# 8-head attentions: rows of value parts padded from 195 to 224 columns

### What does this kernel compute?

```python
Wh = jnp.einsum('nd,hdo->hno', x, W)
f1 = jnp.einsum('hno,ho->hn', Wh, a1)
f2 = jnp.einsum('hno,ho->hn', Wh, a2)
e = jax.nn.leaky_relu(f1[:, :, None] + f2[:, None, :], negative_slope=0.2)
e = jnp.where(adj[None, :, :] > 0, e, NEG_INF)
attention = jax.nn.softmax(e, axis=-1)
h_prime = jnp.einsum('hnm,hmo->hno', attention, Wh)
...
x = _layernorm(x + h_prime_of_all_heads)      # layer 2 with elu around h_prime
```

### What was edited?

A row of value parts takes 224 columns (448 bytes) in SBUF and in the DRAM copy, instead of 195 (390 bytes). GpSimd sets columns 195 to 223 to zero once per layer and buffer; the matmuls still read 195 columns, and the stores to DRAM wait for the zeros. The tiles that are allocated behind `parts` in SBUF move by 6032 bytes per partition.

```diff
--- before.py
+++ after.py
@@ -45,6 +45,9 @@
 B_SHIFT = 30.0
 U_SHIFT = 60.0
 R_TOP = 45.0
+
+
+PART_ROW = 224
 
 
 MARK = 64.0
@@ -133,7 +136,7 @@
         self.x = dram("x_scratch", [NP, D])
         self.h = dram("h_scratch", [NP, D])
         self.rows = dram("r_scratch", [8, NP])
-        self.parts = nc.dram_tensor("parts_scratch", [8, P, T * 2 * 3 * 65], BF16, kind="Internal").ap()
+        self.parts = nc.dram_tensor("parts_scratch", [8, P, T * 2 * PART_ROW], BF16, kind="Internal").ap()
         self.mask_rows = nc.dram_tensor("mask_scratch", [T, P, T * P], U8, kind="Internal").ap()
         self.nc, self.stage_sems = nc, []
 
@@ -1134,7 +1137,7 @@
     sign = sb("sign", [P, S_RING, 2, WIDE // 4], I32)
     below = sb("below", [P, W_RING, 2, WIDE // 4], I32)
     above = sb("above", [P, W_RING, 2, WIDE // 4], I32)
-    parts = sb("parts", [P, 2, T, 2, COLS], BF16)
+    parts = sb("parts", [P, 2, T, 2, PART_ROW], BF16)
     halves = sb("halves", [P, WIDE // P, 2, E])
     sums = sb("sums", [P, HELD, H, E])
     rden = sb("rden", [P, 2, H])
@@ -1223,6 +1226,7 @@
                     sp.dma_start(V[:, :, 0:O], values[h + 1]).then_inc(v_here, 16)
                 if n < BOTH and g == 1:
                     sp.wait_ge(part, parts_made(h))
+                    sp.wait_ge(ones_ready, 3)
                     sp.dma_start(m.parts[h], parts[:, h % 2].rearrange("p j x c -> p (j x c)")).then_inc(parts_stored, 16)
                 if BOTH <= n + 1 < len(UNITS):
                     load_parts(n + 1)
@@ -1247,6 +1251,8 @@
         @block.gpsimd
         def _(pool):
             nc.gpsimd.memset(V[:, :, O:E], 1.0).then_inc(ones_ready, 1)
+            for n in range(2):
+                nc.gpsimd.memset(parts[:, n, :, :, COLS:PART_ROW], 0.0).then_inc(ones_ready, 1)
 
         @block.scalar
         def _(act):
@@ -1540,10 +1546,10 @@
                                     pe.wait_ge(part, (piece_of[j + 1] + 1) * STEPS)
                                 pe.wait_ge(above_made, at + 1)
                             nc.tensor.matmul(acc[:, tile % 8, 0:COLS], high[:, at % W_RING, j % 2, i * P:(i + 1) * P],
-                                             parts[:, h % 2, j, 0], start=j == 0, stop=False)
+                                             parts[:, h % 2, j, 0, 0:COLS], start=j == 0, stop=False)
                             last = nc.tensor.matmul(acc[:, tile % 8, 256:256 + COLS],
                                                     low[:, at % W_RING, j % 2, i * P:(i + 1) * P],
-                                                    parts[:, h % 2, j, 1], start=False, stop=j == T - 1)
+                                                    parts[:, h % 2, j, 1, 0:COLS], start=False, stop=j == T - 1)
                         if b == len(BLOCKS) - 1:
                             last.then_inc(tile_done, 1)
                     if b < len(BLOCKS) - 1:
```

### What does the profiler show before the change?

How to read it: one execution, slowest core, us unless ns; L and a number is a source line. 1 busy time by engine, 2 the same in 40 slices (tenths; PEclk the granted TensorE clock), 3 DMA queues, 4 the chain that set the end, 5 groups by cost and what they waited for, 6 DMA issues and landing times. The chain is left out here.

```text
span 3456.5 us, 78143 instructions
## 1 busy us (share of the span) xinstructions
PE 3225.9 (93%) x29919; PEld 3012.8 (87%) x29919; DVE 2504.0 (72%) x5155; ACT 2028.4 (59%) x2727; POOL 240.9 (7%) x329
## 2 busy tenths in 40 slices
PE   7999999869999977999999999987699999999995
PEld 4777777759999965999999999985599999999995
DVE  3444443867777768988886777778898887677886
ACT  3222222433333344877877888864587887788782
POOL 1222221300000013000000000003100000000000
PEclk9999999989999988999999999998899999999997
DMA  5444433732211147312213433427622221433341
GB/s 183 131 132 126 133 123 98 233 116 63 64 50 50 53 119 237 100 57 67 87 58 147 154 130 133 153 71 210 205 62 58 87 67 66 187 131 130 133 154 51
DMA packets 183991, 398.52 MB, mean 115 GB/s; under 512 B 77451, under 2 KB 79557, under 8 KB 177599
## 3 DMA queue, kind: packets, MB, share of 16 engines
q1 hardware_dynamic: 152591, 340.18, 30.5%
q10 hardware_dynamic: 31152, 54.81, 4.2%
HBM read 273.95 MB, written 120.99 MB: 114 GB/s over the span
## 5 line engine op out<-in xcount | busy, mean ns | idle before, releaser
L1542 PE MATMUL L3a_acc<-L3a_parts,L3a_above 128*128 128x195 bf16 x5408 | 937.7, 248 | 18.9 <-DVE L3a_above L1316 18.9
L1542 PE MATMUL L2a_acc<-L2a_parts,L2a_above 128*128 128x195 bf16 x5408 | 937.0, 248 | 18.0 <-DVE L2a_above L1316 18.0
L1544 PE MATMUL L3a_acc<-L3a_parts,L3a_below 128*128 128x195 bf16 x5408 | 937.7, 249 | 0.0
L1544 PE MATMUL L2a_acc<-L2a_parts,L2a_below 128*128 128x195 bf16 x5408 | 937.0, 249 | 0.0
L1277 ACT ACTIVATE L2a_sign<-L2a_f_row,L_f 128x896 int8<-128x896 f32 (+1 forms) x832 | 748.5, 976 | 168.9 <-DVE L2a_below L1309 160.2
L1277 ACT ACTIVATE L3a_sign<-L3a_f_row,L_f 128x896 int8<-128x896 f32 (+1 forms) x832 | 747.2, 976 | 151.9 <-DVE L3a_below L1309 143.4
L1542 PEld LDWEIGHTS L3a_acc<-L3a_parts,L3a_above 128*128 128x128 fp8e4 x5408 | 533.1, 99 | 20.1 <-issue 19.8
L1542 PEld LDWEIGHTS L2a_acc<-L2a_parts,L2a_above 128*128 128x128 fp8e4 x5408 | 532.8, 99 | 19.1 <-issue 19.0
L1544 PEld LDWEIGHTS L3a_acc<-L3a_parts,L3a_below 128*128 128x128 fp8e4 x5408 | 527.7, 98 | 0.3
L1544 PEld LDWEIGHTS L2a_acc<-L2a_parts,L2a_below 128*128 128x128 fp8e4 x5408 | 527.5, 98 | 0.2
L418 ACT ACTIVATE ag_maskT<-ag_pT 128x384 fp32r<-128x384 bf16 (+1 forms) x234 | 112.4, 480 | 401.5 <-PE ag_pT L459 385.2
(11 more groups left out here) (270 smaller groups left out, 5008.7 us busy)
## 6 DMA issues: line engine op xcount, KB each, us to landing
L2a_parts<-parts_scratch SPq DMA_DIRECT2D x16, 2535.0 KB, 9.6
L3a_parts<-parts_scratch SPq DMA_DIRECT2D x16, 2535.0 KB, 9.7
ag_adj<-in_adj SPq DMA_DIRECT2D x50, 576.0 KB, 3.8
parts_scratch<-L2a_parts SPq DMA_DIRECT2D x8, 2535.0 KB, 10.1
parts_scratch<-L3a_parts SPq DMA_DIRECT2D x8, 2535.0 KB, 10.4
ag_adj<-in_adj SPq DMA_DIRECT2D x25, 511.5 KB, 5.7
mask<-mask_scratch SPq DMA_DIRECT2D x4, 2912.0 KB, 13.7
mask_scratch<-ag_bytes SPq DMA_DIRECT2D x26, 416.0 KB, 6.0
```

Source lines behind the costliest of these rows:

```text
L1542: nc.tensor.matmul(acc[:, tile % 8, 0:COLS], high[:, at % W_RING, j % 2, i * P:(i + 1) * P], parts[:, h % 2, j, 0], start=j == 0, stop=False)
L1544: last = nc.tensor.matmul(acc[:, tile % 8, 256:256 + COLS], low[:, at % W_RING, j % 2, i * P:(i + 1) * P], parts[:, h % 2, j, 1], start=Fa ...
```

### How long did it take before?

| | before |
|---|---|
| median of 3 runs | 3455.49 us (3454.65 to 3456.73) |
| time of the profiled execution | 3458.3 us |
| span of the profiled execution | 3456.5 us |
| TensorE busy | 3225.9 us (93%), 29919 matmuls |
| VectorE busy | 2504.0 us (72%) |
| ScalarE busy | 2028.4 us (59%) |
| GpSimd busy | 240.9 us (7%) |
| DMA | 398.52 MB, mean 115 GB/s |
| matmuls with the parts as moving operand | 4 groups of 5408, 128x195 bf16 |

### What did the forecast say?

TensorE was taken to bound the 8-head attentions: 0 us for the unchanged matmul interval, with memsets and longer transfers nearly hidden, summed to about +0.5 us, giving 3456 us, range 3440 to 3466 us.

### What happened to the run time?

The kernel now needs 1.2% less time.

The kernel after took 3412.30 us (median of 4 runs, 3409.82 to 3413.37) against 3455.07 us before (4 runs, 3453.80 to 3456.73): ratio 0.9875, 95% interval 0.9858 to 0.9892, so 43 us or 1.25% faster. The forecast was no change.

The account below looks back on a forecast made before the run.

Parts of the forecast that it names:

- TensorE sets the time: Second 8-head attention: TensorE busy without a gap from 2550 to 3416 us at full clock, VectorE for 84% and 77%.
- The added work: Memsets on GpSimd and longer transfers of the parts, both hidden; sum with the unchanged matmul interval about +0.5 us.
- two memsets: On GpSimd per layer, 1508 elements, an estimated 1.5 us each, while VectorE waits 5.3 us for the first values.
- transfers of 2912 KB: Transfers of parts, up from 2535 KB: about 10.4 to 12.0 and 9.7 to 11.1 us, hidden in 27 us of TensorE work.
- the term for the step: Interval between matmuls in both 8-head attentions, 86.3 ns each, 21,632 matmuls or 1,867 us: change of 0 us.
- unevenness between steps: Sign expected if row offsets cost time; 36 steps took 3.11 us, two steps always 0.17 or 0.18 us.
- The strongest way to the other side: Aligned rows spare each matmul's read one cycle (9 us, 3446 us) or three (3429 us); faster by over 0.2%: 0.21.

### Why was the prediction wrong?

**What held.** TensorE sets the time of both 8-head attentions: in the windows read, before and after, its granted clock is full (1.00) and it is idle for at most 0.7 of 450 us, and the gain came wholly from the distance between the starts of its matmuls. From first to last start the two attentions take 46.1 us less, and the whole span is 44.9 us shorter. The added work was priced about right and stays nearly hidden: two memsets of 1.35 us each per layer (forecast 1.5), and transfers of 2912 KB that land in 10.2 and 11.2 us (forecast 11.1 and 12.0) beside about 27 us of TensorE work. All that is not matmul steps takes 1.2 us more (forecast 0.5).

**The step that failed.** The prediction put the term for the step, the distance between the starts of two successive matmuls, at 0 us. Its reason was that a cost of where the rows of value parts lie should show as unevenness between steps, and that the steps of the kernel before were even. The mean step fell from 86.35 to 84.17 ns, and 2.18 ns x 21,632 matmuls = 47 us.

The reading failed in two ways. First, the timeline has a resolution of 10 ns and was read two steps at a time; by row of the parts the steps before did differ. The rows are read in blocks of eight, a block over again for each row tile, and two buffers of rows take turns by head. In the first buffer one step in eight takes 83.3 to 83.4 ns and the seven others 86.6 to 88.1; in the second two take 83.3 to 83.9 and the six others 86.6 to 87.9. Mean steps of the first eight rows in ns, each from the start of the row named by its place to the next start:

```
before, first buffer     83.4 87.9 86.6 86.9 86.6 86.6 87.1 86.6
before, second buffer    83.7 87.8 87.1 86.6 83.4 87.9 86.7 87.0
rows of 227              84.9 84.2 87.5 83.3 83.3 84.2 85.8 83.3
after (pitch 448)        84.2 84.1 84.2 84.1 84.2 84.1 84.2 84.1
```

("Rows of 227" is the kernel after with a distance of 454 bytes from row to row.)

Second, neither evenness nor unevenness would have settled it. The rows of 227 columns are uneven too, and their mean is lower; a cost that most steps pay sits in the mean. The sign to follow was the mean, 86.3 ns. Counting one column in each cycle of the granted 2.4 GHz, 195 columns are an estimated 81.3 ns; that leaves 5 ns a matmul, 109 us over both layers, without an owner. The change recovered 2.2 of the 5 ns, and 2.9 stay. The Trainium skill, "TensorE: Matmul & The Clock Gate", section "Wait — 56ns, not 53.3ns?", gives start-to-start as N / 2.4 GHz + about 2.5 ns once warm. By that page 195 columns would be an estimated 83.75 ns; the trace after, at 84.17, agrees to 0.4 ns, and the trace before lay 2.6 ns above it. The same page, section "Back-to-back issue gap", calls that formula the one for an isolated matmul, and for a stream of pairs of weight load and matmul gives about 81 ns at 128 columns and about 131 ns at 512. This kernel is such a stream; at 195 columns, with aligned rows, it lies 0.4 ns from the formula.

**The main cause of the outcome: the rows were packed.** Before, each row of 390 bytes began where the last one ended. With the pitch, the distance from row to row, raised from 390 to 454 bytes, every row starts at the same offset within 64 bytes as before, in the same order, but 64 bytes past the end of the last. That kernel took 3419.75 us, 36.6 us less than the kernel before beside it (3456.30 us) and most of the 43 us gain: 1.77 of the 2.18 ns a step, without any row being aligned better. So it is shown that rows without space between them are the main cost. Why is supported and not isolated: over whole blocks, the kernel before pays about 2.2 ns more for each step in which a row begins in the same 16 bytes in which the row read just before ended. Its two buffers have 7 and 6 such steps in 8, and their mean steps are 86.48 and 86.20 ns, as that price gives. Rows of 200 columns, 10 bytes apart and each at a multiple of 16 bytes, pay nothing (84.17 ns). Rows of 196 columns, 2 bytes apart, share in every second step and take 85.10 ns (3430.03 us), which leaves at most 1.9 ns for such a step, so the price is not the same in every layout.

**The smaller part: the start.** Going on from the pitch of 454 bytes to starts at a multiple of 16 bytes gave the other 7.5 us (3419.75 to 3412.30 us, 84.58 to 84.17 ns). With a pitch of 448 bytes throughout, all rows 2 or 10 bytes past such a multiple cost 17 us (85.00 ns), all rows 14 bytes past it 32 us (85.83 ns). So the eight offsets in turn (84.58 ns) cost less than a start 2 bytes past in every row, and the costs of single offsets don't add up. A pitch of 400 bytes is as good as 448 (3412.35 us): multiples of 16 bytes are enough, and larger ones bring nothing here. Multiples of 8 with space between the rows were not run.

**What it was not.** The change also moved the tiles behind the parts by 6016 bytes. With an unused tile that moved them by 6048 bytes, and the rows as before, the kernel took 3456.36 us, ratio 1.0002 (0.9993 to 1.0012). Nor was it VectorE: it was busy for 208.66 us of a window of 250 us before and for 210.78 us after, and its subtractions of 1690 elements that make the parts took 1912 ns before and 1912 to 1916 ns after.

**The strongest way to the other side** that the prediction named was a cheaper read of aligned rows, by one cycle of 0.42 ns (9 us) or a few, down to 3429 us for three. For the alignment alone that was about right: on top of the space between rows it gave 0.41 ns, one cycle, and 7.5 us. The space between rows, which gave most, was not in the prediction at all. Together they are 5.2 cycles (2.18 ns x 2.4). The range ended at 3440 us, 28 us above the result: it left room for one or two cycles, where the trace had 12 without an owner.

**Left open:** why a constant start at 14 bytes costs twice what 2 or 10 bytes cost, and why 2 and 14 in turn (85.00 ns) are cheaper than their mean (85.4). A row of 390 bytes lies in 25 pieces of 16 bytes when it starts 0, 2 or 10 bytes in, and in 26 when it starts 14 in; that would fit the first, and no run tests it. For the result above neither is needed.

### What carries over to other kernels?

Where a stage is bound by matmuls with a bf16 moving operand, take the distance between their starts, subtract columns over the granted clock, and ask who owns what is left; even steps are no sign that nothing is wasted. Try rows of the moving operand that start at multiples of 16 bytes and do not run into each other, as the fastest layouts here did: rows of 200 columns gave all that rows of 224 did, with 5 unused columns instead of 29 to hold and to transfer. A size that is right for the data (3 x 65 columns) can be wrong for the read.

### What did the runs show of the hardware?

- The step between matmuls of 195 bf16 columns depends on where the moving row lies: 84.17 ns at multiples of 16 bytes, 85.00 ns at 2 or 10 bytes past, 85.83 ns at 14, each time with the same step in every row (202, 204 and 206 cycles of 2.4 GHz).
- Packed rows of 390 bytes cost 86.35 ns; the same offsets with 64 bytes between the rows 84.58 ns. In the packed kernel the buffer with 7 steps in 8 whose row begins in the 16 bytes where the last one ended has a mean of 86.48 ns, the buffer with 6 of 86.20 ns.
- Single steps mislead: with starts 2 and 14 bytes past in turn they alternate at 83.4 and 86.6 ns, and the mean, 85.00 ns, is that of 2 bytes throughout.
- The duration that the profile gives for a matmul hides all this: its median was 247 to 249 ns before and 248 ns after.
